# Own blocks of a linear-attention layer reordered: key norms in one pass, key features beside V, the row-tile epilogue moved within the block, and the last block's remainder written out

**Profile.** One profiled execution on the slowest core, in us unless ns is written; L12 is line 12 of the kernel. 1 busy time (PEld: TensorE's weight loads), 2 busy tenths in 40 slices (PEclk: granted clock), 3 DMA queues, 4 the chain that ended last, 5 costly groups with the idle time before them and its releaser, 6 DMA issues.

```text
span 1660.2 us, 26824 instructions; the slowest of 8 cores (1648.3 to 1660.2 us)
## 1 busy us (share of the span) xinstructions
PE 1488.5 (90%) x9864; PEld 751.5 (45%) x9864; DVE 765.5 (46%) x1202; ACT 691.7 (42%) x1087; POOL 52.0 (3%) x87
## 2 busy tenths in 40 slices
PE   2999978788788846799999999999999999999995
PEld 2666655455554633344344444444444444444442
DVE  3566446665665636474233333333333333333378
ACT  2677666556565724353222222222222222222275
POOL 2000000000000000110000000000000000000000
PEclk9999989999999977899999999999999999999998
DMA  9911102112212146352602202201220220222036
GB/s 169 169 53 54 51 26 71 57 62 82 83 51 73 28 88 153 127 196 83 101 2 51 51 1 51 52 16 37 51 51 2 51 51 4 48 51 39 14 125 230
DMA packets 45167, 114.25 MB, mean 69 GB/s; under 512 B 3921, under 2 KB 6097, under 8 KB 45009
## 3 DMA queue, kind: packets, MB, share of 16 engines
q0 software_dynamic: 30176, 69.51, 20.6%
q1 hardware_dynamic: 14866, 43.02, 7.8%
HBM read 129.59 MB, written 26.21 MB: 94 GB/s over the span
## 4 chain that ended last, share of the span: by engine, by line
PE 72%; ACT 6%; DVE 6%; DVEq 5%; issue 5%; DMA 4%; ACTq 1%; POOL 0%; POOLq 0%
PE psB L749 48%; PE psP L345 7%; PE psP L385 6%; PE psP L523 3%; PE psZ L723 2%; DMA wv_bf<-wqkvT 2%; DVEq L779 2%; DVEq L1129 2%; DVE st L777 1%; PE psPt L317 1%; DMA xt<-x_own 1%; DMA wc<-wcT 1%; ACTq L1187 1%; PE psP L389 1%; PE psF L410 1%
## 5 line engine op out<-in xcount | busy, mean ns | idle before, releaser
L749 PE MATMUL psB<-wc,h 128*128 128x512 bf16 x4096 | 912.8, 380 | 7.0 <-DVE oacc L1113 3.5
L749 PEld LDWEIGHTS psB<-wc,h 128*128 128x128 bf16 x4096 | 390.3, 98 | 492.7 <-issue 45.6
L1113 DVE TENSOR_TENSOR oacc<-oacc,psB 128x1024 f32<-128x1024 f32 x240 | 293.0, 1221 | 542.1 <-PE psB L749 542.1
L1284 ACT ACTIVATE h<-psZ 128x1024 bf16<-128x1024 f32 x128 | 131.1, 1024 | 623.9 <-PE psZ L723 623.8
L385 PE MATMUL psP<-wv_bf,xT 128*128 128x512 bf16 x512 | 142.3, 405 | 10.8 <-DMA wv_bf<-wqkvT 10.8
L1285 ACT ACTIVATE h<-psZ 128x1024 bf16<-128x1024 f32 x128 | 130.2, 1017 | 0.0
L345 PE MATMUL psP<-xT,wk_bf 128*128 128x256 bf16 x1024 | 127.4, 277 | 2.1 <-DVE xT L800 2.0
L345 PEld LDWEIGHTS psP<-xT,wk_bf 128*128 128x128 bf16 x1024 | 98.8, 99 | 18.9 <-issue 6.5
L523 PE MATMUL psP<-wout_bf,ctxT 128*128 128x512 bf16 x256 | 74.9, 422 | 15.3 <-ACT zQ L1155 7.6
L1232 ACT CAST va<-psP 128x512 bf16<-128x512 f32 x64 | 37.2, 582 | 85.3 <-PE psP L389 85.2
L345 PE MATMUL psP<-xT,wq_bf 128*128 128x256 bf16 x512 | 65.6, 272 | 6.0 <-DVE ctx L900 4.1
(11 more groups left out here) (136 smaller groups left out, 1127.4 us busy)
## 6 DMA issues: line engine op xcount, KB each, us to landing
wc<-wcT POOLq DMA_DIRECT2D x16, 2048.0 KB, 15.2
xl<-x_carry SPq DMA_DIRECT2D x16, 512.0 KB, 4.9
xl<-x_own SPq DMA_DIRECT2D x16, 512.0 KB, 3.8
ao_dr<-ao SPq DMA_DIRECT2D x32, 256.0 KB, 2.5
ai<-ao_dr POOLq DMA_DIRECT2D x16, 512.0 KB, 5.3
xt<-x_own POOLq DMA_DIRECT2D x16, 512.0 KB, 4.8
x_dr<-xt POOLq DMA_DIRECT2D x16, 512.0 KB, 3.0
y_out<-oacc SPq DMA_DIRECT2D x16, 512.0 KB, 2.9
```

Source lines behind the costliest of these rows:

```text
L749: m = t.matmul(psB[:, c:c + 512], hb[st % 3][:, cc * 512 + tt * 128:cc * 512 + tt * 128 + 128], wcb[grp % 2][:, cc * 1024 + oh * 512:cc * ...
L1113: v.tensor_tensor(acc, acc, part, op=ALU.add).then_inc(S["v_oa"], 1)
L1284: a.activation(hb[st % 3][:, b * 2048:b * 2048 + 1024], psZ[:, 0:1024], AF.Gelu)
```

**Timings so far.**

- time, median of 3 (lowest to highest): 1660.36 us (1659.19 to 1661.08)
- profiled execution: its time, its span: 1662.2 us, 1660.2 us
- TensorE / VectorE / ScalarE busy: 1488.5 us (90%) / 765.5 us (46%) / 691.7 us (42%)
- TensorE busy and granted clock, 540 to 580 us: 34.32 of 40 us, 1.00
- the same, 580 to 620 us: 19.35 of 40 us, 0.70
- the same, 620 to 660 us: 25.54 of 40 us, 0.79
- first matmul of the feed-forward's c_proj: 686.37 us
- end of blocks 14 and 15 (output bias matmul, from): 563.63 us, 635.33 us

**Computes.**

```python
# attention layer: q, k, v from LN(x); per head, features of q and k
nrm  = norm(z);  zn = z / max(nrm, 1e-12)
proj = einsum('bhtd,rhdm->rbhtm', zn, omega)            # 2 nodes x 32 features
fused = proj**2 * exp(clip(proj*sqrt(2s) - s, -20, 20)) * const
# causal linear attention over T, kv and k as running sums
ctx = einsum('bhtf,bhtfd->bhtd', qf, cumsum(kf * v));  den = max(qf . cumsum(kf), 1e-6)
x = x + LN((ctx / den) @ w_out.T + b_out)
# feed-forward layer: 64 rails of 16 columns, 4 heads, each widened by 4
h = gelu(rails(LN(x)))                                  # 16384 columns
x = x + LN(h @ w_cproj.T)
```

**Change tried.** In the own blocks the key norms of both halves are computed in one pass (norm_k with two halves), right behind the first V projection, and the four feature projections of K (om_k) and ScalarE's and VectorE's key features move beside V; they stood beside Q. VectorE's mask of the first scores comes ahead of the last query feature, and out_resid and out_stats move from ahead of it to late in the block; out_norm and the turn of a tile move to the next block. Each tile has one of two buffers from the first tile on (xt1 and ai1 now lie outside the shared region), and a tile is loaded two tiles ahead: tile 6 is loaded ahead of the first wc group, tile 7 behind the second. Six tiles instead of eight are turned before the feed-forward (NA = 6), so ten are turned within it. The remainder behind the last block, which ran through the common loop with conditions, is written out in an order of its own.

```diff
-            def norm_k(b, h):
-
-                ps = f_bank(("NK", b, h), "v_nk", 2 * b + h + 1)
-                t.wait_ge(S["a_sqk"], 2 * b + h + 1)
-                for tt in range(2):
-                    for q in range(4):
-                        sc = (4 * h + q) * 256 + tt * 128
-                        m = t.matmul(ps[:, 8 * tt + 2 * q:8 * tt + 2 * q + 2], sq[:, sc:sc + 128],
-                                     sel2_bf[:, :], start=True, stop=True)
+            def norm_k(b, h, halves):
+                ps = f_bank(("NK", b, h), "v_nk", nk_count(b, h))
+                t.wait_ge(S["a_sqk"], 2 * b + halves[-1] + 1)
+                for hf in halves:
+                    for tt in range(2):
+                        for q in range(4):
+                            sc, c = (4 * hf + q) * 256 + tt * 128, 16 * hf + 8 * tt + 2 * q
+                            m = t.matmul(ps[:, c:c + 2], sq[:, sc:sc + 128], sel2_bf[:, :],
+                                         start=True, stop=True)
                 m.then_inc(S["p_nk"], 1)
 
...
-                if own:
-                    proj_v(b, 0, 0)
+                proj_v(b, 0, 0)
                 if inner:
                     om_q(a, 3)
-                if own:
-                    proj_v(b, 0, 1)
-                else:
-                    tl(4)
-                    tl(5)
+                proj_v(b, 0, 1)
+                norm_k(b, 0, (0, 1))
                 if inner:
                     scores(a, 0, 0)
-                if own:
-                    proj_v(b, 1, 0)
-                    norm_k(b, 0)
-                    proj_v(b, 1, 1)
+                proj_v(b, 1, 0)
+                om_k(b, 0)
+                proj_v(b, 1, 1)
+                om_k(b, 1)
+                proj_v(b, 2, 0)
                 if inner:
                     scores(a, 0, 1)
-                if own:
-                    proj_v(b, 2, 0)
-                    om_k(b, 0)
-                    proj_v(b, 2, 1)
-                    proj_v(b, 3, 0)
-                    om_k(b, 1)
-                    proj_v(b, 3, 1)
+                proj_v(b, 2, 1)
+                proj_v(b, 3, 0)
+                om_k(b, 2)
+                proj_v(b, 3, 1)
+                om_k(b, 3)
+                if 0 <= b - NC - 3 < NA:
+                    tl(b - NC - 3)
                 if inner:
                     context(a, 0, 0)
                     scores(a, 1, 0)
                     context(a, 0, 1)
-                if own:
-                    proj_q(b, 0, 0)
-                    norm_k(b, 1)
-                    proj_q(b, 0, 1)
+                proj_q(b, 0, 0)
+                proj_q(b, 0, 1)
                 if inner:
...
-            tl(6)
-            tc(NB - 1, 1)
+            a, z = NB - 1, NB - 2
+            tk(a, 0)
+            spread_q(a, 0)
+            spread_q(a, 1)
+            tc(z, 1)
+            om_q(a, 0)
+            tk(a, 1)
+            om_q(a, 1)
+            outp(z, 2, 0)
+            spread_q(a, 2)
+            outp(z, 2, 1)
+            spread_q(a, 3)
+            scores(a, 0, 0)
+            outp(z, 3, 0)
+            om_q(a, 2)
+            outp(z, 3, 1)
+            om_q(a, 3)
+            tl(NA - 1)
+            scores(a, 0, 1)
+            context(a, 0, 0)
+            scores(a, 1, 0)
+            context(a, 0, 1)
+            context(a, 0, 2)
+            state(a, 0)
+            key_sums(a, 0, (0,))
+            scores(a, 1, 1)
+            tc(a, 0)
+            context(a, 1, 0)
+            context(a, 1, 1)
+            outp(a, 0, 0)
+            context(a, 1, 2)
+            outp(a, 0, 1)
+            outp(a, 1, 0)
+            outp(a, 1, 1)
+            tc(a, 1)
             for j in (2, 3):
-                outp(NB - 1, j, 0)
-                outp(NB - 1, j, 1)
-            tl(7)
+                outp(a, j, 0)
+                outp(a, j, 1)
 
...
-                if T % 2 and 5 <= T < 5 + 2 * (NT - NA):
-                    late_tl(NA + (T - 5) // 2)
+                if T % 2 and T < 2 * (NT - NA):
+                    late_tl(NA + T // 2)
...
                     tk(a, 1)
+                if k >= 1:
+                    out_norm(k - 1)
+                if inner:
                     feat_q(a, 0)
                     zn_q(a, 2)
                     feat_q(a, 1)
                     zn_q(a, 3)
                 if z_in:
                     o_stats(z, 2)
+                if nxt:
+                    ln1_stats(b + 1, 0)
                 if inner:
                     feat_q(a, 2)
                 if z_in:
                     o_stats(z, 3)
-                if k >= 0:
-                    out_resid(k)
-                if inner:
+                norm_k(b, 0, (0, 1))
+                if inner:
+                    mask(a, 0, 0)
                     feat_q(a, 3)
-                if k >= 0:
-                    out_stats(k)
-                if inner:
-                    mask(a, 0, 0)
-                if own:
-                    norm_k(b, 0)
+                zn_k(b, 0)
+                zn_k(b, 1)
                 if inner:
                     mask(a, 0, 1)
-                if own:
-                    zn_k(b, 0)
-                    zn_k(b, 1)
                 if nxt:
-                    ln1_stats(b + 1)
+                    ln1_stats(b + 1, 1)
+                feat_k(b, 0)
+                zn_k(b, 2)
+                zn_k(b, 3)
                 if inner:
                     context(a, 0, 0)
                     mask(a, 1, 0)
                     context(a, 0, 1)
-                if own:
-                    norm_k(b, 1)
                 if nxt:
                     ln1_apply(b + 1, 0)
                 if inner:
...
                     key_sums(a, 0, ks + 1)
                 else:
                     key_sums(a, 0, NC)
-                if own:
-                    feat_k(b, 0)
-                    zn_k(b, 2)
+                if k >= 0:
+                    out_resid(k)
                 if inner:
                     mask(a, 1, 1)
                 if nxt:
                     ln1_apply(b + 1, 1)
+                if inner:
+                    tc(a, 0)
+                feat_k(b, 1)
                 if k >= 0:
-                    out_norm(k)
-                if inner:
-                    tc(a, 0)
-                if own:
-                    zn_k(b, 3)
+                    out_stats(k)
                 if inner:
                     context(a, 1, 0)
                     context(a, 1, 1)
                     context(a, 1, 2)
-                if own:
-                    feat_k(b, 1)
-                if inner:
                     o_stats(a, 0)
-                if inner and own:
                     key_sums(a, 1, ks + 2)
-                if own:
-                    norm_q(b)
+                norm_q(b)
                 if inner:
                     o_stats(a, 1)
-            tc(NB - 1, 1)
+            a, z = NB - 1, NB - 2
+            tk(a, 0)
+            zn_q(a, 0)
+            zn_q(a, 1)
+            tc(z, 1)
+            tk(a, 1)
+            out_norm(5)
+            feat_q(a, 0)
+            zn_q(a, 2)
+            feat_q(a, 1)
+            zn_q(a, 3)
+            mask(a, 0, 0)
+            o_stats(z, 2)
+            feat_q(a, 2)
+            feat_q(a, 3)
+            o_stats(z, 3)
+            out_resid(6)
+            mask(a, 0, 1)
+            context(a, 0, 0)
+            mask(a, 1, 0)
+            context(a, 0, 1)
+            context(a, 0, 2)
+            key_sums(a, 0, NC + 2 * (a - NC) + 1)
+            mask(a, 1, 1)
+            tc(a, 0)
+            context(a, 1, 0)
+            context(a, 1, 1)
+            context(a, 1, 2)
+            tc(a, 1)
+            out_stats(6)
             out_resid(7)
             out_stats(7)
-            o_stats(NB - 1, 2)
-            o_stats(NB - 1, 3)
+            for j in range(4):
+                o_stats(a, j)
+            out_norm(6)
             out_norm(7)
...
                     rstd2(2 * (z - NC) + 1)
-                if own:
-                    evict_v(b, 1)
-                    inv_k(b, 0)
-                if not own:
-                    tl(4)
-                    tl(5)
-                if k >= 0:
-                    rstd3(k)
-                if own:
-                    evict_v(b, 2)
-                    evict_v(b, 3)
+                evict_v(b, 1)
+                feat_k(b, 0)
+                evict_v(b, 2)
+                evict_v(b, 3)
                 if nxt:
                     ln1_rstd(b + 1)
-                if own:
-                    evict_q(b, 0)
-                    inv_k(b, 1)
-                    feat_k(b, 0)
+                if 0 <= k - 1 < NA:
+                    tl(k - 1)
+                feat_k(b, 1)
+                evict_q(b, 0)
                 if inner:
                     state(2 * q + 1)
                 else:
                     state(2 * NC)
-                if own:
-                    evict_q(b, 1)
-                    square_q(b, 0)
...
-            def ai_in(k):
-                r = SLOT[k]
```

(164 more changed lines are left out.)

136 lines of the change are left out of this document (59 added, 77 removed).

**After the run.** Run time went down by 5.8%.

The changed kernel takes 1564.01 us (median of 4, 1562.18 to 1565.07) against 1660.72 us before: a ratio of 0.9417, 95% interval 0.9401 to 0.9433, so about 97 us faster. The forecast was 1616 us, a gain of 44 us, with 1636 as its upper and 1600 as its lower bound: the sign was right, the size was not, by a factor of two. Some executions of these kernels run with one or both dies at a lower clock and take some per cent longer; every ratio, profile and time given here is of executions without that.

The account below looks back on a forecast made before the run. TensorE was taken to set the pace, its fixed order letting one late VectorE instruction stop it. Gains of 23 + 18 + 7 - 4 = 44 us gave 1616 us, 1600 to 1636 us in 8 of 10 cases.

Parts of the forecast that it names:

- Blocks 9 to 14, forecast 18 us: Earlier own blocks: the second scores' wait for the mask, 19.6 us in six, should go; 18 us net kept.
- new waits of one or two microseconds per block: Own blocks: ScalarE's key features between V evictions, with three projection banks, likely bring new waits, counted against the gain.
- The mask's term: Earlier own blocks: with out_resid and out_stats behind the mask, the second scores' wait of 19.6 us in six should go.
- The slow clock behind a wait: Block 15: about 2 us of slow matmuls after the long wait; elsewhere each such wait halves the clock for a while.
- Block 15, forecast 23 us: Late out_resid and earlier loads of tiles 5 and 6 remove a 20.6 us wait and about 2 us of slow matmuls.
- The remainder behind block 15, forecast 7 us: Behind the last block: the mask's 6.23 us wait shrinks, the normalised tile's 2.80 us wait leaves; 7 us gain kept.
- The feared stop at tile 7's load: Slower case: tile 7's load, some 20 us behind wc, stops the remainder; with eviction delays 1676 us; chance of slower 0.04.
- The feed-forward, forecast 4 us lost: Two turns come back in the feed-forward, where one costs 0.61 us and a wait of 1.30 us: 4 us lost.

**Why the prediction was right in sign and half in size.**

The main cause of the 97 us is that TensorE stopped waiting, several times per block, for ScalarE and VectorE instructions that their program order made late, and that its clock then stayed up. Blocks 9 to 14, six of the eight own blocks, fell from 56.3 to 45.4 us each, 65.5 us in all: 47.0 us of TensorE's idle time and 18.5 us of its busy time. The largest single step there is the move of the key features from beside the Q projections to beside the V projections: with this alone put back, the kernel took 1598.1 us instead of 1565.1, 4.5 us more in each of these blocks.

- **Blocks 9 to 14, forecast 18 us, measured 65.5 us: the step that failed.** The forecast took one wait there, that of the second scores for VectorE's mask (19.6 us over the six blocks), put every other wait of TensorE at nothing, and held the move of the key features to be a cost: ScalarE's features between the V evictions, with three projection banks, should bring new waits of one or two microseconds per block. The opposite happened. The waits for ScalarE's Q evictions were 22.1 us before and 3.3 us after, those for the context divisions 9.5 and 1.4 us, those for the turned row tile 5.4 and 0.8 us. The new waits, for ScalarE's query features, came to 3.2 us in all six blocks, and none for a V eviction came up. The rows of the old waits stood in the same view as the mask's and were larger in sum; they were not summed. ScalarE had about 2.7 us of key features between two Q evictions, where TensorE needed the bank back; beside V it has the time. With the key features put back beside Q, the Q evictions were waited for by 15.8 us again, with the granted clock at 0.96. That edit moves the features on three engines together, so ScalarE's share in it is read from the waits.
- **The mask's term had the right mechanism and about the right size.** With the epilogue (out_resid and out_stats) back ahead of the mask and nothing else undone, the kernel took 1575.5 us (2.0 us more per block), and the second scores waited for 5.4 us in all. With the key features beside Q again as well, then the second scores half a V projection earlier and the last query feature ahead of the mask, the wait was back at 16.2 us, and the last two moves had added 1.5 us per block. The two steps are 3.5 us per block on the slowest cores and 2.9 us over all eight, 17 to 21 us in six blocks, where the forecast kept 18 us.
- **Two smaller parts were not foreseen.** With the key norms in two passes as well, the waits for the mask and for the Q evictions were all back (19.6 and 22.4 us), and a block took 53.6 us instead of 52.5 in the mean of eight cores: the one pass is worth 1.1 us per block. The last 2.8 us per block (2.5 over eight cores) stay open; the waits for the context divisions (0.7 us there, 9.5 us before) are the largest of what did not come back, and which move took them away (the turn's new place, the second pair of tile buffers or the rest of VectorE's order) was not tried.
- **The slow clock behind a wait was given a size in one place only.** The forecast put about 2 us of slow matmuls behind the long wait of block 15 and named the effect, without a figure, for the other blocks. There the matmuls, 2594 before and 2593 after, took 276.2 and 257.8 us, at a granted clock of 0.94 and 0.99: 18.5 us of the 65.5 us.
- **Block 15, forecast 23 us, measured 27.7 us.** The cause named was right: VectorE stood at out_resid for a tile whose load, queued behind 2 MB of weights, took 20.6 us, and TensorE's second scores waited 20.65 us. It was said that the change takes this away twice, and each step does suffice for most of it: with the old order of the loads alone the kernel took 1566.2 us and VectorE waited 3.58 us, with the early epilogue alone block 15 took 45.7 us, and with both undone VectorE waited 16.04 us, TensorE 17.19 us, and block 15 took 62.7 us instead of 44.0. So these two hold 18.7 of the 27.7 us. The rest fits the order within the block, which the forecast left out there: the key features beside Q alone cost block 15 7.4 us on the slowest core, 5.6 us over eight.
- **The remainder behind block 15, forecast 7 us, measured 4.9 us.** The second scores' wait of 6.23 us became two of 2.44 and 2.66 us, and the feed-forward's first rails batch waits 4.85 us for the last output eviction, since the output statistics now stand behind those of two row tiles. The feared stop at tile 7's load did not come: its out_resid started at 574.32 us with no idle time before it.
- **The feed-forward, forecast 4 us lost, measured 2.2 us** on the slowest cores and 1.6 us in the mean of eight. The cores of one execution differ there by 4 to 5 us, so what the two turns cost that moved there is not shown.

**What to carry to other kernels.**

Sum every wait of the bottleneck engine in the stage that a change touches, not the one that the change seems to be about: here the largest group (22.1 us, against 19.6 us for the wait that was looked at) hung on work that only moved within the block. When an engine that is 42% busy over the whole execution appears as the releaser of many short waits, look at what its program puts between two evictions of the same buffers, and move that to where nobody waits. Add to the waits the slow matmuls behind them: here 18.5 us beside 47.0 us of idle time. And judge a step of a microsecond per block by the mean of all cores: by the slowest cores alone the norms' one pass seemed worth 0.4 us, and it is 1.1 us.

**What the runs showed of the hardware.**

In blocks 9 to 14 before, with 43 listed waits of at most 4.3 us each in 337.9 us, the granted clock was 0.94 and the matmuls of that stretch took 7% longer than after (276.2 against 257.8 us); with most of the waits gone the clock was 0.99. The two levels, 1.2 and 2.4 GHz, are seen in single groups: in block 15 before, four V matmuls took 1.82 us right after a wait of 20.65 us and 0.97 us a few microseconds later. The Trainium skill, page "TensorE: Matmul & The Clock Gate", section "Part 1: The HAM clock gate", says that the clock is set by how busy TensorE has been recently; the trace agrees, 0.79 in block 15 before and 1.00 after, with the same work.

The 16 loads of the xt tiles, 512 KB each, took 4.8 us from issue to landing in the median before; that of tile 5, issued behind a weight group of 2 MB on the same queue, took 20.6 us.
